# A kernel of LSTM, banded attention with layer norm, GRU and experts: epsilon as a 129th column of the rows in PSUM, VectorE's variance operations removed

## The diff under test

The rows of the attention move from column 0 of each chunk's PSUM bank to column 256, where V was computed. V's bias product is made 129 columns wide; its last column puts the square root of 128 times epsilon beside the rows, once per chunk, and the products of the rows leave that column as it is. ScalarE's Square takes 129 columns with the scale 128 to the power -1/2, so its sum is the variance plus epsilon, and GpSimd waits for that sum alone. The four VectorE operations between them, and their semaphore, go. The bias tiles have 129 columns, and the last one is set once by a memset; the four products of the other stages that read the bias tile read its first 128 columns, by the name `biases` (left out below).

```diff
--- before.py
+++ after.py
@@ -97,9 +97,10 @@
         gu_rest = sb("gu_rest", [128, 2 * D])
         gu_parts = sb("gu_parts", [128, PARTS, 3 * D], BF16)
         bias = small[0:BROWS, BIAS:BIAS + D]
-        bias_rest = sb("bias_rest", [BROWS, D])
-        bias_parts = sb("bias_parts", [BROWS, D], BF16)
-        bias_all = sb("bias_all", [BROWS, D])
+        bias_rest = sb("bias_rest", [BROWS, D + 1])
+        bias_parts = sb("bias_parts", [BROWS, D + 1], BF16)
+        bias_all = sb("bias_all", [BROWS, D + 1])
+        biases = bias_parts[:, 0:D]
         NBIAS, GRU_BIAS, QKV_BIAS = 10, 4, 7
         gate_rows = sb("gate_rows", [BROWS, NBIAS + NE * KH])
         pick_unit = sb("pick_unit", [BROWS, NE * KH], BF16)
@@ -155,8 +156,7 @@
 
         qkv_chunks = sb("qkv_chunks", [128, NCH, 3, CH])
         sT = sb("sT", [128, NCH, WIDE])
-        squares = sb("squares", [128, D])
-        square_sum = sb("square_sum", [128, NCH])
+        squares = sb("squares", [128, D + 1])
         var_eps = sb("var_eps", [128, NCH])
         rstd = sb("rstd", [128, NCH])
         normed = sb("normed", [128, NCH, D])
@@ -206,6 +206,11 @@
         def attn(j, lo, n=CH, rows=128):
             return ps[0:rows, j, lo:lo + n]
 
+        ROWS_AT_COLUMN = 2 * CH
+
+        def attn_rows(j, n=D):
+            return attn(j, ROWS_AT_COLUMN, n)
+
 
         cond_rows_pre = ps[0:BROWS, G_BANK + NCH - 1, 0:D]
 
@@ -250,7 +255,7 @@
 
         qkv_pre, qkv_ready = stage_sem("qkv_pre"), stage_sem("qkv_ready")
         s_pre, s_ready, o_pre = stage_sem("s_pre"), stage_sem("s_ready"), stage_sem("o_pre")
-        sq_ready, var_ready, rstd_ready = stage_sem("sq_ready"), stage_sem("var_ready"), stage_sem("rstd_ready")
+        sq_ready, rstd_ready = stage_sem("sq_ready"), stage_sem("rstd_ready")
         norm_step_dve, norm_step, normT_pre, x2_ready = stage_sem("norm_step_dve"), stage_sem("norm_step"), stage_sem("normT_pre"), stage_sem("x2_ready")
         x2_own_ready, base_ready = stage_sem("x2_own_ready"), stage_sem("base_ready")
         base_guard_ready, own_change_ready = stage_sem("base_guard_ready"), stage_sem("own_change_ready")
@@ -439,7 +444,7 @@
             def inv_deviation():
 
                 for j in range(NCH):
-                    pool.wait_ge(var_ready, j + 1)
+                    pool.wait_ge(sq_ready, j + 1)
                     pool.tensor_tensor(rstd[:, j:j + 1], var_eps[:, j:j + 1], neg_half[:, j:j + 1],
                                        ALU.pow).then_inc(rstd_ready, 1)
 
@@ -486,12 +491,12 @@
                 def square(j):
                     act.wait_ge(o_pre, j + 1)
                     wait(act, sq_ready, j)
-                    act.activation(squares[:, :], attn(j, 0), ACT.Square,
-                                   accum_out=square_sum[:, j:j + 1]).then_inc(sq_ready, 1)
+                    act.activation(squares[:, :], attn_rows(j, D + 1), ACT.Square, scale=D ** -0.5,
+                                   accum_out=var_eps[:, j:j + 1]).then_inc(sq_ready, 1)
 
                 def scale(j):
                     act.wait_ge(rstd_ready, j + 1)
-                    act.activation(normed[:, j, :], attn(j, 0), ACT.Copy, scale=rstd[:, j:j + 1]).then_inc(norm_step, 1)
+                    act.activation(normed[:, j, :], attn_rows(j), ACT.Copy, scale=rstd[:, j:j + 1]).then_inc(norm_step, 1)
 
                 for j in range(first, NCH):
                     take_qkv(j)
@@ -612,6 +617,7 @@
 
             dve.memset(warm[:, 0:1], 0.0).then_inc(warm_set, 1)
             link(dve.memset(zeros[:, :], 0.0))
+            dve.memset(bias_all[:, D:D + 1], (D * LN_EPS) ** 0.5)
             dve.memset(top[:, :], UNMATCHED)
 
             dve.wait_ge(consts_ready, 1)
@@ -629,9 +635,9 @@
             dve.tensor_scalar(x16_neg[:, :], x16[:, :], -1.0, None, ALU.mult).then_inc(x16_neg_ready, 1)
             dve.wait_ge(small_in, 16)
             dve.tensor_copy(cond16[:, :], cond).then_inc(prep_step, 1)
-            dve.tensor_copy(bias_parts[:, :], bias).then_inc(prep_step, 1)
+            dve.tensor_copy(biases, bias).then_inc(prep_step, 1)
             dve.wait_ge(prep_step, 2)
-            dve.tensor_tensor(bias_rest[:, :], bias, bias_parts[:, :], ALU.subtract).then_inc(prep_step, 1)
+            dve.tensor_tensor(bias_rest[:, 0:D], bias, biases, ALU.subtract).then_inc(prep_step, 1)
 
             def lstm(k0, n, rough=0, beside={}):
                 for s in range(n + LAG):
@@ -683,11 +689,11 @@
 
             def bias_second():
                 dve.wait_ge(prep_step, BIAS_REST)
-                prep(dve.tensor_copy(bias_parts[0:64, :], bias_rest[0:64, :]))
+                prep(dve.tensor_copy(bias_parts[0:64, 0:D], bias_rest[0:64, 0:D]))
 
             def bias_third():
                 dve.wait_ge(prep_step, BIAS_REST + 1)
-                prep(dve.tensor_tensor(bias_parts[0:32, :], bias_rest[0:32, :], bias_parts[0:32, :], ALU.subtract))
+                prep(dve.tensor_tensor(bias_parts[0:32, 0:D], bias_rest[0:32, 0:D], bias_parts[0:32, 0:D], ALU.subtract))
 
             def wh_rounded():
                 dve.wait_ge(wh_in, 16)
@@ -739,7 +745,7 @@
             def all_biases():
 
                 dve.wait_ge(cond_rows_sum, 1)
-                prep(dve.scalar_tensor_tensor(out=bias_all[:, :], in0=bias, scalar=v_mean[0:BROWS, 1:2], in1=cond_rows_pre,
+                prep(dve.scalar_tensor_tensor(out=bias_all[:, 0:D], in0=bias, scalar=v_mean[0:BROWS, 1:2], in1=cond_rows_pre,
                                               op0=ALU.subtract, op1=ALU.add))
 
             def bias_step(n):
@@ -786,15 +792,9 @@
                     dve.wait_ge(s_pre, j + 1)
                     dve.tensor_tensor(sT[:, j, 0:n], attn(j, 0, n), mask[:, 0:n], ALU.mult).then_inc(s_ready, 1)
 
-                def variance(j):
-
-                    dve.wait_ge(sq_ready, j + 1)
-                    dve.tensor_scalar(var_eps[:, j:j + 1], square_sum[:, j:j + 1], 1.0 / D, LN_EPS, ALU.mult,
-                                      ALU.add).then_inc(var_ready, 1)
-
                 def scale(j):
                     dve.wait_ge(rstd_ready, j + 1)
-                    dve.tensor_scalar(normed[:, j, :], attn(j, 0), rstd[:, j:j + 1], None, ALU.mult).then_inc(norm_step_dve, 1)
+                    dve.tensor_scalar(normed[:, j, :], attn_rows(j), rstd[:, j:j + 1], None, ALU.mult).then_inc(norm_step_dve, 1)
 
                 def add_x(j):
                     at = slice(j * CH, (j + 1) * CH)
@@ -807,16 +807,12 @@
                     step()
                 masked(1)
                 masked(2)
-                variance(0)
-                variance(1)
                 masked(3)
                 for step in beside[1]:
                     step()
                 dve.wait_ge(x_lnb_ready, 1)
                 add_x(0)
                 scale(1)
-                variance(2)
-                variance(3)
                 add_x(1)
                 scale(3)
                 add_x(2)
...
@@ -1173,9 +1169,9 @@
                     states = l_h[:, 1 + j * CH:1 + (j + 1) * CH]
                     wait(pe, l_ifo_ready, last - (NCH - 1 - j))
                     wait(pe, l_g_ready, last - (NCH - 1 - j))
-                    mm(attn(j, 0), bias_parts[:, :], pick_gate[:, QKV_BIAS, :], start=True)
-                    mm(attn(j, CH), bias_parts[:, :], pick_gate[:, QKV_BIAS + 1, :])
-                    mm(attn(j, 2 * CH), pick_gate[:, QKV_BIAS + 2, :], bias_parts[:, :])
+                    mm(attn(j, 0), biases, pick_gate[:, QKV_BIAS, :], start=True)
+                    mm(attn(j, CH), biases, pick_gate[:, QKV_BIAS + 1, :])
+                    mm(attn(j, 2 * CH, D + 1), pick_gate[:, QKV_BIAS + 2, :], bias_parts[:, :])
                     wait(pe, l_h_ready, last - (NCH - 1 - j))
                     mm(attn(j, 0), qkv[:, 0:D], states)
                     mm(attn(j, CH), qkv[:, D:2 * D], states)
@@ -1192,9 +1188,9 @@
                 def rows(j):
 
                     pe.wait_ge(s_ready, j + 1)
-                    ins = mm(attn(j, 0, D), sT[:, j, 0:CH], qkv_chunks[:, j, 2, :], start=True)
+                    ins = mm(attn_rows(j), sT[:, j, 0:CH], qkv_chunks[:, j, 2, :], start=True)
                     if j:
-                        ins = mm(attn(j, 0, D, SPAN), sT[:, j, CH:WIDE], qkv_chunks[:, j - 1, 2, :])
+                        ins = mm(attn(j, ROWS_AT_COLUMN, D, SPAN), sT[:, j, CH:WIDE], qkv_chunks[:, j - 1, 2, :])
                     ins.then_inc(o_pre, 1)
 
                 pe.wait_ge(prep_step, BIAS_SPLIT)
...
```

More of the change, by code:

```diff
@@ L1040, in gate_biases @@
                 for g in range(4):
-                    mm(l_pre(j, g), bias_parts[:, :], pick_gate[:, g, :], start=(start and g == 0))
+                    mm(l_pre(j, g), biases, pick_gate[:, g, :], start=(start and g == 0))
             def exact_x(s):
@@ L1158, in gru_constants @@
                 for g in (1, 2):
-                    mm(g_pre(j, g), bias_parts[:, :], pick_gate[:, GRU_BIAS + g, :], start=(g == 1))
```

(5 more changed lines are left out.)

## What the kernel has to compute

```python
qkv = x @ W_qkv + b_qkv                    # x: the LSTM's output
q, k, v = jnp.split(qkv, 3, axis=-1)
scores = jnp.einsum('bid,bjd->bij', q, k) / scale
scores = scores * _band_mask(T, 32, x.dtype)[None, :, :]
out = jnp.einsum('bij,bjd->bid', scores, v)
mu = jnp.mean(out, axis=-1, keepdims=True)
var = jnp.var(out, axis=-1, keepdims=True)
return (out - mu) * jax.lax.rsqrt(var + 1e-5) * w + b
```

## The kernel as it stood

| what | before |
|---|---|
| time, median of 3 | 131.99 us |
| span of the profiled execution, slowest core | 130.5 us |
| spans of the 8 cores | 129.4 to 130.5 us |
| PE, DVE, ACT, POOL busy | 114.1, 118.5, 104.7, 8.6 us |
| chain that ended last | DVE 35%, PE 34%, ACT 13%, issue 11%, DMA 3% |
| granted TensorE clock, mean of cores | 0.998 to 1.000 |

### Profiler output for the unedited kernel

One profiled execution on the slowest core, in us unless ns is written; L12 is line 12 of the kernel. 1 busy time (PEld: TensorE's weight loads), 2 busy tenths in 40 slices (PEclk: granted clock), 3 DMA queues, 4 the chain that ended last, 5 costly groups with the idle time before them and its releaser, 6 DMA issues.

```text
span 130.5 us, 3709 instructions; the slowest of 8 cores (129.4 to 130.5 us)
## 1 busy us (share of the span) xinstructions
PE 114.1 (87%) x1149; PEld 86.2 (66%) x1149; DVE 118.5 (91%) x497; ACT 104.7 (80%) x451; POOL 8.6 (7%) x35
## 2 busy tenths in 40 slices
PE   5989999996878789999778888889989999899980
PEld 1379899893344346897554544568768999677960
DVE  3899999999999999993499999999999999999970
ACT  4379999898998987764679999999999999874700
POOL 7501000000000000043300000000000000000000
PEclk9999999999999999999999999999999999999999
DMA  2625343405300000000000000000000000000001
GB/s 54 185 58 213 86 106 88 120 24 138 101 1 0 0 5 3 0 0 5 3 0 0 0 8 0 0 3 5 3 0 0 0 5 0 5 0 0 5 5 30
DMA packets 4104, 4.10 MB, mean 31 GB/s; under 512 B 232, under 2 KB 3696, under 8 KB 4080
## 3 DMA queue, kind: packets, MB, share of 16 engines
q1 hardware_dynamic: 3936, 3.74, 10.1%
q10 hardware_dynamic: 144, 0.08, 0.4%
HBM read 3.76 MB, written 0.07 MB: 29 GB/s over the span
## 4 chain that ended last, share of the span: by engine, by line
DVE 35%; PE 34%; ACT 13%; issue 11%; DMA 3%; DVEq 1%; SPq 0%
PE ps L1021 33%; DVE g_new L846 5%; DVE g_rough L858 4%; DVE l_c L676 4%; DVE l_d L661 4%; DVE l_ig L654 3%; DMA wx_x<-in_wx_x 3%; ACT l_ifo L477 3%; DVE l_h L649 3%; DVE g_rh L837 2%; ACT l_tc L475 2%; DVE g_d L868 2%; ACT g_rz L525 2%; ACT g_cand L513 2%; ACT g_rz L527 2%
## 5 line engine op out<-in xcount | busy, mean ns | idle before, releaser
L477 ACT ACTIVATE l_ifo<-ps 128x384 f32<-128x384 f32 (+1 forms) x52 | 25.0, 480 | 0.0
L470 ACT ACTIVATE l_g<-ps 128x128 f32<-128x128 f32 (+1 forms) x52 | 14.4, 276 | 6.0 <-PE ps L1021 3.7
L676 DVE TENSOR_TENSOR_SCAN l_c<-l_ifo,l_c,l_ig 128x128 f32<-128x128 f32 (+1 forms) x39 | 18.5, 473 | 0.2
L525 ACT ACTIVATE g_rz<-ps 128x128 f32<-128x128 f32 (+1 forms) x60 | 16.9, 282 | 1.7 <-PE ps L1021 1.0
L513 ACT ACTIVATE g_cand<-ps 128x128 f32<-128x128 f32 (+1 forms) x60 | 17.7, 295 | 0.7 <-PE ps L1021 0.5
L1021 PE MATMUL ps<-warm_rhs 128*128 128x384 bf16 (+1 forms) x59 | 16.0, 367 | 1.5 <-POOL warm_rhs L399 1.5
L527 ACT ACTIVATE g_rz<-ps 128x128 f32<-128x128 f32 (+1 forms) x60 | 16.7, 278 | 0.0
L475 ACT ACTIVATE l_tc<-l_c 128x128 f32<-128x128 f32 (+1 forms) x52 | 15.8, 304 | 0.6
L846 DVE TENSOR_TENSOR g_new<-g_rz,g_cand 128x128 f16<-128x128 f16 (+1 forms) x64 | 15.2, 237 | 0.1
L1021 PE MATMUL ps<-g_rough,gu_parts 128*128 128x128 f16 x80 | 11.7, 222 | 3.0 <-DVE g_rough L858 0.4
L1021 PEld LDWEIGHTS ps<-l_d,wh_parts 128*128 128x128 bf16 x96 | 5.4, 97 | 13.2 <-DVE l_d L661 13.2
(11 more groups left out here) (185 smaller groups left out, 305.5 us busy)
## 6 DMA issues: line engine op xcount, KB each, us to landing
w<-in_W SPq DMA_DIRECT2D x8, 256.0 KB
rest<-in_rest SPq DMA_DIRECT2D x1, 768.0 KB, 5.1
wx_x<-in_wx_x SPq DMA_DIRECT2D x1, 320.0 KB, 3.8
wh<-in_Wh SPq DMA_DIRECT2D x1, 256.0 KB, 2.7
wx_x<-in_wx_x SPq DMA_DIRECT2D x1, 192.0 KB, 4.2
small<-in_small ACTq DMA_DIRECT2D x1, 80.0 KB, 3.5
out<-sums SPq DMA_DIRECT2D x1, 64.0 KB, 2.7
b<-in_b SPq DMA_DIRECT2D x1, 4.0 KB
```

The costliest lines, as they stand in the source:

```text
L470: act.activation(cell[:, j, :], l_pre(j, 3), ACT.Tanh).then_inc(l_g_ready, 1)
L477: act.activation(ifo[:, j, :, :].rearrange("p g t -> p (g t)"), l_pre(j, 0, 3), ACT.Sigmoid).then_inc(l_ifo_ready, 1)
L525: act.activation(rz[:, j, 0, :], g_pre(j, 0), ACT.Sigmoid).then_inc(g_r_ready, 1)
L676: dve.tensor_tensor_scan(l_c[:, j * CH:(j + 1) * CH], ifo[:, j, 1, :], ig[:, j, :], l_c[:, j * CH - 1:j * CH] if j else 0.0, ALU.mult, ALU ...
```

## Timing with the edit

The kernel now needs 0.93% more time.

The kernel became slower by a little under one per cent. Its median was 133.67 us (133.25 to 134.03), that of the kernel before 132.51 us (131.95 to 133.56) beside it; the ratio is 1.0093, 95% interval 1.0052 to 1.0134. All ratios here are those on record, worked out from executions in the faster of the chip's two states, and so they need not be the quotients of the medians.

What follows compares the result with a forecast made beforehand. TensorE, VectorE and ScalarE were taken to hold the kernel in turn, busy 87, 91 and 80%. 131.99 us less 0 to 0.2 for order, against at most 0.2 added by bias operations, gave 131.9 us, range 131.1 to 132.6.

Steps and rivals of the forecast that it cites:

- The attention stage: Where the change acts: end set by TensorE's program order, then its ping-pong with VectorE, hardly by the variance; no size given.
- Deviations 2 and 3 sooner by 0.5 us, for nothing: Attention: reciprocal deviations come about 0.5 us sooner, but chunk 2's transposition at 63.67 us stands behind eight TensorE products.
- At most 0.2 us for the odd bias rows: LSTM, VectorE: bias operations grow from 128 to 129 columns, an odd count, costing at most 0.2 us in all.
- The strongest way to a slower kernel: Bias tiles: odd rows slow each preparing operation and shift what stands behind, together by 1 us, giving 133.0 us.
- less 0 to 0.2 us for small effects of order: Gain subtracted from 131.99 us in the sum, after the attention stage's variance operations were judged hardly to set its end.

## Review

### Why the prediction was wrong

The prediction said 131.9 us, 131.1 to 132.6, no loss worth naming; the kernel took 133.67 us at first, 0.93% more than the kernel before (interval 0.52 to 1.34%), and 0.66% more (0.24 to 1.07%) in a later comparison. Part of the distance is the base: the sum started from 131.99 us, and the kernel before had 132.51 us beside the changed one. The rest is a loss where about 0.1 us of gain was forecast.

**The main cause: the position of VectorE's instructions.** The change takes four variance operations out of VectorE's stream and puts one memset in, so that all of it behind the attention stands three instructions earlier. At records of VectorE (its waits counted) that are 128 apart its stream can pause, and an 8 KB load on an instruction queue follows 0.52 to 0.97 us later. What a pause costs depends on the instruction in front of which it falls. Before the change the three in the GRU cost 0.08, 0.04 and 0.00 us. After it they fall in front of a scan and of two `g_new` and cost 0.21, 0.32 and 0.21 us, at 76, 94 and 112 us of the span, and 0.03 us more behind each `g_new`. VectorE, ScalarE and TensorE form a ring there, and nothing gives the time back: the stretch from the first operation of the GRU's preparation (`gu_rest`) to the experts' top-two operation grew from 55.98 to 56.66 us on every core (to 0.02 us), that is by 0.68 us or 0.5% of the time. Three one-element memsets in an idle moment at the start of VectorE gave it all back: 132.08 us against 131.96 us for the kernel before, the stretch 55.98 to 56.04 us. The kernel before with just three VectorE instructions fewer at its start lost without the rest of the change: 132.92 us, the stretch 56.63 to 56.69 us (another 0.16 us of its loss lie ahead of the attention). The same memsets behind the experts changed nothing (132.73 us), and seven of them at the start brought other pauses (132.90 us, 56.80 us). The Trainium skill, "Runtime: NRT & Kernel Launch", section "Instruction fetch mechanics", says that an engine's instructions are fetched in blocks of 16 KiB, 256 instructions, and that crossing a boundary is "mostly hidden". The traces agree that there is a fetch beside the stream, but for VectorE they have 128 records and 8 KB between pauses, and up to 0.37 us that, if the pauses are such crossings, was not hidden; the measurement decides. What is shown is that the loss goes with the position of the instructions. That the pause itself is a wait for instructions is argued, from the distance of 128 and from the load, which begins only behind it. Why a pause is hidden behind one instruction and not behind another is open.

**The attention stage: right.** The prediction said that this stage is set by TensorE's order and by its ping-pong with VectorE, and that the variance operations are hardly on that path. From the first Square to the first operation of the GRU's preparation it took 6.78 us before and 6.79 us after.

**Deviations 2 and 3 sooner by 0.5 us, for nothing: right, with one detail missed.** GpSimd's third power started 3.70 us behind the first Square before and 3.07 us after, so 0.63 us sooner, and the fourth 0.33 us sooner (4.22 to 3.89 us). Chunk 2's scaling on ScalarE gained only 0.03 us of it (4.28 to 4.25 us): the profile puts 0.43 us of idle time ahead of it down to issue, and ScalarE's program has the read of a register from memory there. Chunk 3's scaling on VectorE came 0.33 us sooner. The transposition of chunk 2 started 4.94 us behind the first Square in both kernels, as forecast.

**At most 0.2 us for the odd bias rows: a safe bound, far too wide.** The four operations took 216, 279, 212 and 272 ns before and 219, 282, 219 and 278 ns after, 19 ns more together. From the last of them to VectorE's cast of `gu_parts` at the start of the attention the cores needed 27.18 us before and 27.21 us after. With three memsets at the start and the same wide rows it was 27.16 to 27.19 us, so not even these 0.03 us are a price of the wider rows. The strongest way to a slower kernel was sought in these rows, and it was not that one.

**The step that failed** is the term "less 0 to 0.2 us for small effects of order" in the sum. It rests on the silent assumption that removed operations which are on no critical path change times only around them, and only for the better. The effect of order measured +0.68 us, in the GRU, 15 to 50 us behind the place of the change. The sum had no term for such a shift of the instruction stream, and no upward risk beyond the bias rows.

**What stays open.** 0.71 us of the 1.16 us between the first two medians are accounted for by the stretches (0.68 in the GRU and 0.03 behind the bias operations). The rest is not shown to be the change's. The time is that of the slowest of eight cores, and in the profile of the first comparison three cores got their second piece of x late: the cast that waits for it started at 5.85 to 6.25 us instead of 4.92. One of these three, the slowest of all (core 2), also had TensorE slow for longer.
```profile
9.33 0.15 PEld L1017 LDWEIGHTS ps<-x_neg,wx 128*128 128x128 bf16 x1
...
10.92 0.10 PEld L1017 LDWEIGHTS ps<-x_neg,wx 128*128 128x128 bf16 x1
```

Two of VectorE's operations of the LSTM, 2.27 us apart on the other cores, were 3.39 us apart on this one, 1.12 us lost. Landings at 6.2 us and later were also seen in profiles of kernels with ratios of 1.0066 and 1.0063, so a first ratio of 1.0093 can hold such a part. Nor does it take the change: in the kernel before with three VectorE instructions fewer, core 1 had the first record of the full clock at 10.85 us and the span of that core was 132.9 us, against 130.5 to 131.2 us on the others. But single profiles do not prove what set the time of each run.

### What to carry to other kernels

Where three engines hand work around in a ring of under 1 us per step, removing instructions that cost nothing can lose half a per cent far behind the place of the change, because pauses of an engine's instruction stream (here VectorE's, 128 records apart) now fall in front of other instructions. Before judging a small change, compare both traces by stretches on every core; if a stretch with the same code has grown, number the engine's records, look for a fixed distance between the late ones, and try a few one-element memsets in an idle moment ahead of them. Here that made the changed kernel equal to the one before and no faster, as its own gain was nil from the start.

### What the runs showed of the hardware that was not expected

- VectorE paused in front of records whose numbers are 128 apart (443, 571, 699), in the changed kernel, in that with memsets at its end or seven at its start, and in the kernel before with three instructions fewer, for 0.19 to 0.37 us; the same pauses cost 0 to 0.08 us where they fall on other instructions. Each is followed after 0.52 to 0.97 us by an 8 KB transfer on an instruction queue.
- At one place these pauses repeat to 0.03 us over cores and runs, while the start of the launch varies much more: the cast behind the second load of x started between 4.86 and 6.41 us over the cores of seven profiles.
- A releaser named by the profile was 0.99 us old in the worst place (`g_rz` ready at 93.69 us, `g_new` started at 94.68 us): it was the last semaphore known and not what VectorE waited for.
